# Order of an image's loads and stores on one DMA queue, in the convolution stage of an attention-plus-convolution kernel

**Profile.** The page is one execution under the profiler, slowest core; times in us unless marked ns, Lnnn a source line. Parts: engine busy times, 40 slices in busy tenths (PEclk is TensorE's granted clock), DMA queues, the critical chain, the costliest instruction groups (busy, mean ns, idle before and its releaser), DMA issues. The chain is left out here.

```text
span 9088.2 us, 324141 instructions
## 1 busy us (share of the span) xinstructions
PE 8003.4 (88%) x118096; PEld 6686.6 (74%) x118096; DVE 6782.4 (75%) x12770; ACT 5807.5 (64%) x10803; POOL 2286.5 (25%) x2136
## 2 busy tenths in 40 slices
PE   7999999999999999999999999999999477777776
PEld 6777777777777777777777777777777366666665
DVE  7888888888888888888888888888887344444443
ACT  5666665656666666666666666666665577777776
POOL 2211111111111111111111111111121254444444
PEclk9999999999999999999999999999999788888888
DMA  3222222222222222222222222222221688888887
GB/s 126 76 73 72 72 73 69 72 70 72 70 73 72 72 73 73 71 73 73 71 72 72 71 73 73 71 71 73 72 77 50 168 177 180 178 177 184 183 180 154
DMA packets 1097220, 875.26 MB, mean 96 GB/s; under 512 B 958885, under 2 KB 981976, under 8 KB 1091844
## 3 DMA queue, kind: packets, MB, share of 16 engines
q1 hardware_dynamic: 1092868, 850.63, 38.7%
q0 software_dynamic: 3584, 13.69, 0.4%
HBM read 509.56 MB, written 355.49 MB: 95 GB/s over the span
## 5 line engine op out<-in xcount | busy, mean ns | idle before, releaser
L421 POOL TENSOR_TENSOR t_sb<-t_sb,mx 113x441 f32<-113x441 f32 (+1 forms) x1536 | 1276.6, 845 | 5323.4 <-DVE mx L651 5323.4
L1075 PE MATMUL bank<-z,band 128*64 128x112 f32 x24576 | 1423.0, 273 | 573.1 <-ACT z L1052 439.9
L488 ACT ACTIVATE p_sb<-t_sb 113x441 f32<-113x441 f32 (+1 forms) x1536 | 818.5, 533 | 1619.6 <-POOL t_sb L421 1562.0
L1075 PEld LDWEIGHTS bank<-z,band 128*64 128x64 f32 x24576 | 1284.8, 145 | 711.4 <-ACT z L1052 563.8
L1052 ACT ACTIVATE z<-y_img,rows 128x116 f32<-128x116 f32 x3072 | 1484.0, 581 | 450.0 <-DMA y_img<-y_patch 381.3
L781 PE MATMUL ps_scores<-k_sb,q_sb 96*49 96x147 f32 x16384 | 1300.3, 302 | 125.7 <-issue 110.0
L1105 DVE SCALAR_TENSOR_TENSOR gated_z<-bank,small,z 128x464 f32<-128x464 f32 x768 | 538.4, 701 | 1144.0 <-PE bank L1075 1136.9
L1084 POOL TENSOR_TENSOR y_img<-gated_z,y_img 128x464 f32<-128x464 f32 x512 | 955.1, 1891 | 1024.0 <-DVE gated_z L1105 1023.9
L781 PEld LDWEIGHTS ps_scores<-k_sb,q_sb 96*49 96x49 f32 x16384 | 1021.1, 129 | 229.0 <-issue 223.6
L811 PEld LDWEIGHTS bank<-v_sb,pt 113*49 113x49 f32 x24576 | 895.7, 128 | 205.3 <-issue 111.5
L644 DVE TENSOR_TENSOR t_sb<-ps_scores,bias_sb 113x441 f32<-113x441 f32 (+1 forms) x1536 | 854.7, 556 | 191.3 <-PE ps_scores L781 184.7
(11 more groups left out here) (78 smaller groups left out, 11080.1 us busy)
## 6 DMA issues: line engine op xcount, KB each, us to landing
y_img<-y_patch SPq DMA_DIRECT2D x128, 1392.0 KB, 22.9
out<-y_img SPq DMA_DIRECT2D x512, 294.0 KB
xres<-in_x SPq DMA_DIRECT2D x485, 252.0 KB
xin<-in_x SPq DMA_DIRECT2D x470, 252.0 KB
y_patch<-y_strip SPq DMA_DIRECT2D x1152, 70.9 KB
y_patch<-y_strip SPq DMA_DIRECT2D x384, 73.5 KB
y_patch<-y_strip SPq DMA_DIRECT2D x288, 60.8 KB
xres<-in_x SPq DMA_DIRECT2D x485, 34.1 KB
```

The lines of the kernel that those rows point to most:

```text
L421: nc.gpsimd.tensor_tensor(t_sb[0:PAIRP, p0:p1], t_sb[0:PAIRP, p0:p1], mx[0:PAIRP, p0:p1].unsqueeze(3).broadcast_to([PAIRP, p1 - p0, NH, TOK]),
L488: nc.scalar.activation(p_sb[0:PAIRP, :, p0:p1, 0:TOK].rearrange("q h p k -> q p h k"), t_sb[0:PAIRP, p0:p1], ACT.Exp).then_inc(exp_done, 1)
L1075: mm = nc.tensor.matmul(conv_bank(g)[rows_, BLK * i + b0:BLK * i + b0 + OUTB], band[:, block, CG * g + i, rows_], z[g % 3][:, i, NWB * blo ...
```

**Old kernel.**

| | before |
|---|---|
| median of 3 runs | 9094.64 us (9085.6 to 9102.5) |
| the profiled execution: its own time, its span | 9090.02 us, 9088.2 us |
| busy PE / DVE / ACT / POOL over the span | 88% / 75% / 64% / 25% |
| DMA moved over the span | 875.26 MB, mean 96 GB/s |
| in the convolution stage, 7700 to 7828 us: busy PE / DVE / ACT / POOL | 95.61 / 53.49 / 100.78 / 63.98 us of 128 |
| there: DMA busy share, rate | 0.84, 180 GB/s |

**Task.**

```python
# x: 32 images of 112 x 112 x 96, float32
x = x + window_attention(group_norm(x))        # layer 0, 7 x 7 windows, shifted by 3
x = x + conv_gate(group_norm(x), kernel, alpha, bias)   # layer 1

def conv_gate(x, kernel, alpha, bias):
    # depthwise 5 x 5 convolution, one filter per channel (feature_group_count=ch)
    conv = lax.conv_general_dilated(x, kernel[:, :, None, :], window_strides=(1, 1), padding='SAME',
                                    dimension_numbers=('NHWC', 'HWIO', 'NHWC'), feature_group_count=ch)
    gate = conv * alpha[0, 0] + bias[0, 0]
    return gate * x + x
```

**Patch.** Before, the 16 stores of a finished image are all issued, and then the statistics rows and the four loads of the image that replaces it. After, the load of row group r-1 is issued after the stores of row group r, so the order on the queue is: stores 0, stores 1, rows, load 0, stores 2, load 1, stores 3, load 2, load 3. Each load still waits for the stores of its own row group. The transfers themselves and all other engines' programs are the same; the last two images have no loads behind them.

```diff
                 def finish(n, u):
                     sp.wait_ge(added_dve, 1 + len(DVE_ADDS) * (n + 1))
                     sp.wait_ge(added_pool, 2 + len(POOL_ADDS) * (n + 1))
-                    for r in range(PR):
-                        store(n, u, r)
+
+                def exchange(n, u, ahead):
+
+                    finish(n, u)
+                    for r in range(PR + 1):
+                        if r < PR:
+                            store(n, u, r)
+                        if ahead and r > 0:
+                            sp.wait_ge(out_stored[r - 1], 16 * NWB * (n + 1))
+                            if r == 1:
+                                load_rows(n + 2, u)
+                            load(n + 2, u, r - 1)
 
                 with sp.Fori(0, NI // 2 - 1) as k:
                     for u in range(2):
-                        n = 2 * k + u
-                        finish(n, u)
-                        load_rows(n + 2, u)
-                        for r in range(PR):
-                            sp.wait_ge(out_stored[r], 16 * NWB * (n + 1))
-                            load(n + 2, u, r)
+                        exchange(2 * k + u, u, True)
                 for u in range(2):
-                    finish(NI - 2 + u, u)
+                    exchange(NI - 2 + u, u, False)
```

**Estimate beforehand.** It took the transfers and the add-store-load-start loop to bound the convolution stage. Three more turns save 7.5 us per two-image loop, 3.7 us a period, 112 us over 30 exchanges, giving 8983 us, range 8850 to 9105.

**Outcome.** Faster: a run takes 1.6% less time than it did.

The changed kernel takes 8944.34 us (median, 8936.21 to 8949.1), against 9090.12 us beside it: ratio 0.9837, 95% interval 0.982 to 0.9854, 146 us less. Its profiled execution spans 8947.1 us.

What follows compares the result with a forecast made beforehand.

Steps and rivals of the forecast that it cites:

- What bounds the stage: Convolution stage: transfers and the loop add, store, load successor, ScalarE start bound it; one loop spans two images.
- Where the transfers gain: At store-to-load turns: three of four move into the middle of the image, each passing about 0.45 MB more, 2.5 us.
- slices of 234 to 267 GB/s: 7.5 us profile slices at store-to-load turns, against some 180 GB/s around them, read as about 0.45 MB more each.
- three more turns an image: Between last add and last landing: three more store-to-load turns would save about 7.5 us.
- Its size: Transfers' saving: about 7.5 us from last add to last landing, so 3.7 us a period, 112 us over 30 exchanges.
- ScalarE's part of the loop: ScalarE's own work in the convolution stage: 1484 us over 32 images, 46.4 us each, setting a floor near 8800 us.
- The waits cost little: SyncE's waits for stores, now ahead of later stores: 0.6 us each, with the next group's stores queued behind.
- The way to the other side: Four waits an image, up to 1.3 us each, leave the queue dry: 156 us more, 9250 us; slower had chance 0.13.

**Why the prediction was right, and where its reason was wrong.**

The prediction said 8983 us, 112 us less; measured were 8944 us, 146 us less. It had the loop that bounds the stage right and the place of the gain wrong, so that its figure came near is partly luck. An image is stored and loaded in four row groups. The main cause is that the stores of row groups 2 and 3, issued behind a load that is still moving, land 5.2 and 5.3 us after it; before, they landed 7.4 and 7.7 us after the stores ahead of them. These 4.6 us are about half of the 9.4 us by which the loop of the even images, two images long, became shorter; the other half lies in ScalarE's passage, where TensorE stands idle less for its instructions (2.9 us), and in the time from its end to the last add (1.7 us).

*What bounds the stage: right.* It said that the loop "add, store, load the successor, start on it" bounds the stage and spans two images, so that the period gains half of what the transfers gain. In the trace before (even images, which share one of the two buffers), the last add of an image to the last landing of its successor (60.1 us), the start (0.8), ScalarE's passage (50.5) and its end to the last add (8.9) make 120.3 us, and two measured periods are 120.2 us. After the change they are 55.1 + 1.0 + 47.6 + 7.2 = 110.9, measured 110.8. About 9.4 us less in each of 15 pairs is 141 us.

*Where the transfers gain: wrong.* It said that at each turn from stores to loads reads and writes mix and 0.45 MB more go through, which it read from slices of 234 to 267 GB/s; three more turns an image would save 7.5 us. These peaks are load packets of 44.5 KB counted whole at their start: with their bytes spread over the time that each took, the same slices hold 169 to 210 GB/s. With the loads cut into quarters the slices don't exceed 223 GB/s, and in the old order the transfers of even images take 60.0 us as before. An image's four loads take 28.8 us before and 28.7 after, though three of them now follow stores. The gain lies at the other turn, from a load to the stores behind it. On a queue that was empty, stores go at 162 and 171 GB/s, about 440 packets a us, and SyncE's issues follow each other at about 1.6 us. Behind a load that is still in flight, SyncE issues three stores ahead, and when the load ends they run at 252 GB/s, some 630 packets a us. SyncE's timeline before shows it issue all 16 stores, and only then the loads:

```profile
7736.84 33.24 SPq L1004 DMA_DIRECT2D out<-y_img  x16
7770.27 1.55 SPq L990 DMA_DIRECT2D rows<-rows_dram  x1
7772.07 3.23 SPq L995 DMA_DIRECT2D y_img<-y_patch  x4
```

After the change a row group's four stores stand between single loads, and the first are issued while the load ahead of them moves:

```profile
7773.21 1.47 SPq L995 DMA_DIRECT2D y_img<-y_patch  x1
7774.85 10.37 SPq L1004 DMA_DIRECT2D out<-y_img  x4
7785.42 1.17 SPq L995 DMA_DIRECT2D y_img<-y_patch  x1
7786.86 9.43 SPq L1004 DMA_DIRECT2D out<-y_img  x4
7796.48 5.24 SPq L995 DMA_DIRECT2D y_img<-y_patch  x2
```

That this is the main cause is shown by holding those stores back until the load ahead of them had landed: same turns and the same transfers (but for the rows of statistics, loaded in two halves), and the kernel took 9179 us, worse than before the change; the held stores went at 169 GB/s, and the last add to the last landing took 71.2 us. Of those 16 us more than with the change, 9 lie in the two held row groups, which landed 9.7 and 9.8 us after the load. The waits are half of that: a held row group's first packet started 2.3 us (median) after the landing. The rest, 2.2 us each, is what the change had gained there.

*Its size: 5.0 us in the even images and 7.3 us in the odd ones, not 7.5 in all.* Either buffer's turn became 9.4 us shorter, so the transfers are half of the gain by the even images (75 us over 15 pairs) and three quarters by the odd ones, where the last add to the last landing fell from 65.6 to 58.3 us: 4.5 us of that are again the stores of row groups 2 and 3, and 2.0 us an earlier landing of row groups 0 and 1, which are issued while the other buffer's loads still move. The Trainium skill ("Perfetto Trace Analysis", section "What 'DMA-bound' means") says that the slices of an issuing sequencer are descriptor generation, and that large descriptors are what matters then. Here the same store of 784 pieces took 0.4 us to issue, or 4.4 us behind two others and a load, so the slice holds a wait too. When the stores were made of 28 pieces, SyncE still took 23.6 us for 16 of them on an empty queue, against 26.7 us with 784 pieces (even images of the kernel before), and 9.6 us behind loads. The measurement decides: on an empty queue large pieces hardly shortened the issue, and behind loads they did.

*What it left out: ScalarE's part of the loop.* It took ScalarE's passage as fixed. In even images it fell from 50.5 to 47.6 us, and the time to the last add from 8.9 to 7.2: 4.6 us a pair, about 69 us, the other half. In odd images the passage stayed (46.7 and 46.6 us), and the time to the last add fell from 7.0 to 4.4. Before, four loads in a row hold the DMA engines for some 29 us, and TensorE stands 1.3 to 6.5 us at a time in the middle of ready work, at places of its program that lie 124 or 125 matmuls or a multiple apart; these gaps are 132 us before and 58 us after. Cutting the loads into quarters in the old order, which left the transfers of even images at 60.0 us, brought the gaps to 88 us, ScalarE's passage to 46.9 us and the kernel from 9086 to 9043 us, so the size of the load packets makes part of these gaps. What TensorE waits for is a block of instructions: each of the 49 gaps before ends 1.3 to 1.7 us after the end of a 16 KB packet of the instruction queue. That this packet comes late because it waits behind load packets is inferred: the profile doesn't show when it was asked for. The Trainium skill ("DMA: Bandwidth & Descriptors", section "Queues, rings and completion order") says that an engine takes turns between queues packet by packet; the trace agrees in so far as smaller load packets left fewer and shorter gaps (46 of 88 us in all, against 49 of 132). On the changed kernel the same cut still gave 29 us, so the change removed only a part. What shortens the end of an image, from ScalarE's last output to the last add, was not tried.

*TensorE's granted clock follows.* Where the gaps and the wait for loads shrink, it falls less often to its lower level. Over 7700 to 8300 us, before:

```profile
7700.00:8300.00 600.00, 446.06 (x7666) 403.10 (x7668) 246.14 (x320) 462.89 (x959) 297.39 (x160) 0.88 0.84 179
```

and after:

```profile
7700.00:8300.00 600.00, 465.91 (x8274) 419.23 (x8276) 264.73 (x344) 501.18 (x1039) 319.62 (x171) 0.92 0.90 195
```

The mean went from 0.88 to 0.92. From ScalarE's first output of the stage to the last add, the time at 1.2 GHz went from 437 us in 46 stretches to 267 us in 25. What this gave back by itself was not separated.

*The waits cost little: right.* SyncE's waits for stores rose from 15.6 to 86.6 us in 30 images, under 3 us an image. Other transfers are queued meanwhile: from an image's first store to the last landing of its successor, all but 0.2 us at most (mean) has a packet in motion, before as after. The way to the other side, a queue that runs dry, put at 9250 us, is real: with two waits that do empty the queue, for the landing of loads 0 and 1, 3.7 us an image (even images) pass without a packet in motion, and the kernel took 9179 us.

What stays open: why stores on an empty queue go so slowly. A row group's four stores (1.2 MB) took some 7.5 us to land behind the ones ahead in 784 pieces each, and 6.7 us in 28, so about 160 and 180 GB/s by estimate. The pace of their issue does not explain it: the four held stores of a row group were issued in 4.3 us and took 7.5 us to start all their packets. Stores in 28 pieces and in the new order ran at 430 ns a packet in row groups 2 and 3, and at 730 to 790 ns in groups 0 and 1 of the same images, so neither the packet nor the target sets the pace.

**What to carry to other kernels.**

When stores alone leave the DMA engines at 75 to 80% busy, and the issuing engine is busy all that time, try to put each small batch of them behind a load that is already in flight: here three stores issued in its shadow, and the fourth behind them, went half as fast again (252 against 165 GB/s). A DMA change also moves engines that wait for no data: look for idle time with no releaser on the engine with the longest program, and try smaller load packets. Don't read more throughput from a rate peak in a short slice where large packets start; test it with smaller packets or a longer stretch.

**What the runs showed of the hardware that was not expected.**

- How long SyncE takes to issue a store of 294 KB followed what was queued ahead: on an empty queue 0.4 us for the first two and mostly 1.5 us (28 pieces) or 1.4 to 1.9 us (784 pieces) for the later ones of 16; behind a load just issued 0.4 us for the first and 3.5 to 4.6 us for the third and fourth with 784 pieces, and some 0.3 to 0.5 us each with 28 (new order, quartered loads).
- Stores issued behind a load in flight started some 630 packets of 384 bytes a us, stores on an empty queue some 450, though SyncE issued the latter faster than they moved.
- TensorE stood idle for its next instructions while loads in packets of 44.5 KB moved: its 49 gaps with no releaser, 132 us, each end 1.3 to 1.7 us after a packet of the instruction queue. Cutting the load packets to 11 KB at the same rate gave 43 us (old order) and 29 us (new order).
- With quartered loads, large stores and the new order the transfers of an even image took 49.5 us instead of 60.1, and the kernel, writing its output in another arrangement, 8854.72 us.
